# Recommender kernel: the table's last row comes in as a column and is spread by TensorE, and the gather indices are worked out in fewer operations and in another place

## The chip, the cores and the metric

The kernel runs on one core of one Trainium2 chip. The time is the device time of one execution in microseconds (us), the median of several runs. Beside it stands one execution taken by the hardware profiler; all rows come from that one. PE is TensorE, PEld its weight load, DVE is VectorE, ACT is ScalarE, POOL is GpSimd and SP is SyncE. A q behind the name (SPq, ACTq, POOLq) means that engine's sequencer, which also issues DMAs.

## The reference

2048 samples have 13 continuous and 26 categorical fields. Every field becomes an embedding of 64 numbers; all pairwise dot products of the 39 embeddings are appended, and two dense layers with layer norm follow.

```
cont_emb = emb_table[:13][None, :, :] * conts[:, :, None]
cate_emb = emb_table[cates]              # table 12500 x 64, indices may lie past its end
cc    = concatenate([cont_emb, cate_emb], axis=1)             # 2048 x 39 x 64
pairs = einsum('bfd,bgd->bfg', cc, cc)[:, ROWS, COLS]         # 741 pairs
X = concatenate([cont_emb, cate_emb, pairs])                  # 3237 columns
X = relu(layernorm(X @ W1 + b1))                              # 1024
X = relu(layernorm(X @ W2 + b2))                              # 1024
out = sigmoid(X @ Wout + bout)
```

The categorical indices as drawn reach up to 99999, past the table's 12500 rows. Such an index has to give the table's last row.

## The kernel before, in words

**Tiles.** The batch is cut into 16 tiles of 128 samples. For each tile POOL issues 26 indirect DMAs (gathers, lines 520 and 523), one for each categorical field; each brings 128 rows of 64 numbers into `xb`, one row to each partition. They form four groups (`GROUPS`: 8, 6, 6 and 6 gathers). PE transposes a group when it has landed (line 577), ACT rounds it to the high part (line 794), DVE takes the low part (line 1122), and PE multiplies the group with W1 in three products per K tile and half (lines 553 to 555). `xb` has one buffer: a gather of the next tile waits until the same group of this tile was transposed. From tile 2 on, the gathers also wait at a few places (`progress`) for PE's later steps of the tile before, and in group 2's first for all the transposes of the tile before. Layer 2 follows when layer 1 has been done for all tiles; h1 goes over DRAM in between.

**Tile 0's gathers.** The table with its last row repeated (`table`, a copy in DRAM, `table_scratch` in rows) is not there yet when tile 0 begins. So the first three groups of tile 0 (20 gathers, line 520) read the input table itself with a bounds check: an index past the end writes nothing. For these, ACT first fills `xb` with the table's last row (`fill`, line 874, one copy for each group), and the first gather waits for the first fill and for the first 20 columns of indices (`idx_done`). The last row comes to `last_row`, all 128 partitions, by one DMA in which each partition reads the same 256 bytes (line 407). The fourth group and all later tiles read `table` (line 523), after its four copies, its last rows and the rest of the indices are there.

**Indices.** `index_chain` (lines 1058 to 1064) does four DVE operations: int to float, the offset for negative indices, its addition, and the lower and upper bound. It runs for 20 columns and then, after `rows_in`, for the other 396.

**W1.** SP loads W1 in pieces of 512 KB, four in flight (`IN_FLIGHT`, line 438): first four pieces for "V", the product of the first 13 table rows with W1's continuous part (line 636; the 64-row piece goes to `h_row`), then the K tiles into `raw_lo`. ACT rounds a K tile (line 862) and DVE takes its low part `w_lo` from two SBUF operands (line 1138). V needs `vbd`, which DVE builds from the transposed first 13 rows (`eT`, from `e13`, line 626); the small products `ee` between these rows go over PE (line 629) to `ee_bc`.

**Order.** Each engine's order is the order of the code. PE's is the lists FIRST, SECOND and STEADY.

Of the kernel before, what the change touches and what calls it, by code (L numbers as in the profile page):

```python
# [136 lines left out]
def build(nc, conts, cates, emb, W1, b1, g1, be1, W2, b2, g2, be2, Wout, bout, rows, out):  # L137
# [3 lines left out]
    with ExitStack() as memory:  # L141
# [3 lines left out]
        def sem(name):  # L145
            return memory.enter_context(nc.semaphore(name))
# [37 lines left out]
        last_row = sb("last_row", [P, DIM])  # L184
        ee_bc = sb("ee_bc", [P, NN])
# [52 lines left out]
        last_row_in = sem("last_row_in")  # L238
# [15 lines left out]
        vbd_ready = sem("vbd_ready")  # L254
        s_ready = sem("s_ready")
# [61 lines left out]
        def stands_alone(eng):  # L317


            eng.sem_inc(passed, 1)  # L320

# [83 lines left out]
        def _(sp):  # L405
            sp.dma_start(e13[:, 0, :], emb[0:CONT, :]).then_inc(e13_in, 16)
            sp.dma_start(last_row[:, :], emb[VOCAB - 1:VOCAB, :].to_broadcast([P, DIM])).then_inc(last_row_in, 16)
            sp.dma_start(e13[:, 1, :], emb[0:CONT, :]).then_inc(e13_in, 16)
# [20 lines left out]
            sp.dma_start(raw_lo[EK + FT][PART - 1:PART, :], b1.unsqueeze(0)).then_inc(b1_in, 16)  # L429
            for s, row in feature_tiles():  # L430
                loads.append((raw_lo[EK + s][:, :], W1[row:row + P, :], w1_in[EK + s]))
            for n, (to, of, landed) in enumerate(loads):
                if n == 2 * IN_FLIGHT:
                    sp.wait_ge(last_row_in, 16)
                    sp.dma_start(table[VOCAB:VOCAB + P, :], last_row[:, :]).then_inc(last_rows_in, 16)
# [114 lines left out]
        def _(pe):  # L550
# [73 lines left out]
            pe.wait_ge(ident_ready, 2)  # L624
            pe.wait_ge(e13_in, 32)
# [3 lines left out]
            nc.tensor.matmul(tr[:, 1, 0:NN], ones, ee, start=True, stop=True).then_inc(s_ready, 1)  # L629
# [12 lines left out]
            for n in V_FIRST:  # L642
                v_product(n)
# [133 lines left out]
        def _(act):  # L777
# [8 lines left out]
            act.dma_start(rows_sb[:, :], rows).then_inc(rows_in, 16)  # L786
            act.dma_start(conts_sb[:, :], conts.rearrange("(p x) f -> p (x f)", x=TILES)).then_inc(conts_in, 16)
# [82 lines left out]
            def fill(g):  # L870
# [3 lines left out]
                nc.scalar.copy(to, last_row[:, :].unsqueeze(1).to_broadcast([P, 2 * (b - a), DIM])).then_inc(filled, 1)  # L874

            act.wait_ge(last_row_in, 16)
            for g in range(NG - 1):
                fill(g)
            w1_hi_parts(0, 1, 2, 3, 4, 5)
# [151 lines left out]
        def _(dve):  # L1031
# [14 lines left out]
            def indices(x, par):  # L1046

                dve.wait_ge(idx_step, 8)
# [5 lines left out]
            dve.wait_ge(cates_in, 16)  # L1054
            def index_chain(n, a, b, to, most, count=idx_step):

                f, s = cates_f[:, a:b], shift[:, a:b]
                nc.vector.tensor_copy(f, cates_sb[:, a:b]).then_inc(idx_step, 1)
                dve.wait_ge(idx_step, n + 1)
                TS(s, f, 0.0, float(VOCAB), ALU.is_lt, ALU.mult).then_inc(idx_step, 1)  # L1060
                dve.wait_ge(idx_step, n + 2)
                TT(f, f, s, ALU.add).then_inc(idx_step, 1)
                dve.wait_ge(idx_step, n + 3)
                TS(to.bitcast(I32), f, 0.0, most, ALU.max, ALU.min).then_inc(count, 1)

            bounded = 2 * GROUPS[NG - 1][0]
            index_chain(0, 0, bounded, idx[:, 0, 0:bounded], float(VOCAB), idx_done)
            dve.wait_ge(rows_in, 16)
            nc.vector.tensor_copy(limit[:, :], rows_sb[:, :]).then_inc(idx_step, 1)
            index_chain(4, bounded, TILES * CATE, idx_all[:, bounded:TILES * CATE], limit[:, 0:1])  # L1070
            dve.wait_ge(idx_step, 8)
            dve.sem_inc(idx_done, 1)
# [4 lines left out]
            step(nc.vector.memset(feats[:, CONT_AT + CONT + 1:PACKED], 0.0))  # L1077
# [396 lines left out]
```

## Time and profile before

| | us |
|---|---|
| median of 3 runs | 770.68 (769.99 to 771.81) |
| the profiled execution, its own time | 770.79 |
| its span | 769.3 |
| PE busy | 727.8 (95%) |
| DVE busy | 582.9 (76%) |
| ACT busy | 515.9 (67%) |
| POOL busy | 474.0 (62%) |

The profiled execution's time is 1.5 us more than its span, and 0.11 us more than the median. Busy shares are means over stages with different limits: an engine with 62% can set the pace of a stage if its next instruction can never start earlier. The chain that ended last (the page's fourth part) gives PE 47% of the span, POOL 27% and "issue" 15%; most of that issue time lies between POOL's gathers.

### The profile page before, as it was taken

The numbers are of one execution on the slowest core, as the hardware profiler recorded it, in microseconds if no ns is written. First come the engines' busy times: TensorE is split into PE (matmuls) and PEld (weight loads), VectorE is DVE, ScalarE is ACT, GpSimd is POOL, SyncE is SP. The second block draws the span as 40 slices with busy tenths as digits, with TensorE's granted clock in tenths as the row PEclk, the third lists the DMA queues.
The fourth block names the chain that finished last, engine by engine and source line by source line (L and its number), as shares of the span: only waits on it lengthen the run. The fifth ranks groups of instructions, "written<-read, shape, count | busy, mean of one in ns | idle before, by whom it ended". The sixth has DMA issues, their size and how long they took to land.

```text
span 769.3 us, 11972 instructions
## 1 busy us (share of the span) xinstructions
PE 727.8 (95%) x3583; PEld 593.4 (77%) x3583; DVE 582.9 (76%) x1735; ACT 515.9 (67%) x977; POOL 474.0 (62%) x450
## 2 busy tenths in 40 slices
PE   5888899999999999999999999999999999999995
PEld 1556678888888878778887787878878888888884
DVE  7577988887888878778787787878786556566568
ACT  4687886877868768686776768768675545535541
POOL 5777777777777777777777777777000443433431
PEclk9999999999999999999999999999999999999998
DMA  8960112111111111111111011113462101101000
GB/s 318 366 236 25 28 52 55 28 54 35 45 54 26 52 26 53 53 26 53 27 53 53 26 53 26 53 27 105 168 223 80 55 29 55 55 27 55 27 1 0
DMA packets 26645, 53.51 MB, mean 70 GB/s; under 512 B 10964, under 2 KB 11272, under 8 KB 26555
## 3 DMA queue, kind: packets, MB, share of 16 engines
q1 hardware_dynamic: 10570, 31.29, 11.7%
q0 software_dynamic: 13312, 13.20, 6.7%
q10 hardware_dynamic: 2736, 8.71, 2.9%
q8 instruction: 12, 0.20, 0.1%
q14 instruction: 15, 0.11, 0.1%
HBM read 45.20 MB, written 11.63 MB: 74 GB/s over the span
## 4 chain that ended last, share of the span: by engine, by line
PE 47%; POOL 27%; issue 15%; DVE 6%; DMA 2%; ACT 2%; POOLq 0%; SPq 0%; ACTq 0%; DVEq 0%
POOL xb L523 26%; PE acc L553 14%; PE acc L554 13%; PE acc L555 13%; PE gr L619 1%; PE tr L619 1%; PE gr L721 1%; PE tr L721 1%; DMA xb<-in_L_rec_emb_table,idx_all 1%; PE tr L577 1%; ACT g_move L807 1%; DMA h_scratch<-h_row 1%; DVE w_lo L1138 1%; DVE g_still L1130 1%; DVE dots L1204 1%
## 5 line engine op out<-in xcount | busy, mean ns | idle before, releaser
L523 POOL DMA_INDIRECT xb<-table_scratch,idx_all x396 | 384.8, 972 | 120.7 <-issue 120.1
L553 PE MATMUL acc<-w_hi,x_hl 128*128 128x512 f32 x416 | 171.6, 412 | 5.7 <-DVE x_hl L1122 5.6
L555 PE MATMUL acc<-w_hi,x_hl 128*128 128x512 f32 x416 | 164.4, 395 | 0.0
L554 PE MATMUL acc<-w_lo,x_hl 128*128 128x512 f32 x416 | 164.0, 394 | 0.0
L537 POOL TENSOR_TENSOR raw_lo<-raw_lo,raw_hi 128x1024 f32<-128x1024 f32 x14 | 33.5, 2391 | 146.4 <-ACT raw_lo L1004 146.4
L553 PE MATMUL acc<-w_hi 128*128 128x512 f32 x256 | 100.9, 394 | 0.0
L555 PE MATMUL acc<-w_hi,w_lo 128*128 128x512 f32 x256 | 99.7, 389 | 0.0
L801 ACT CAST g_still<-x_hl 64x384 fp32r<-64x384 f32 (+1 forms) x128 | 98.0, 766 | 2.5
L554 PE MATMUL acc<-w_lo,w_hi 128*128 128x512 f32 x256 | 99.7, 389 | 0.0
L553 PEld LDWEIGHTS acc<-w_hi,x_hl 128*128 128x128 f32 x416 | 79.5, 191 | 20.9 <-issue 4.5
L555 PEld LDWEIGHTS acc<-w_hi,x_hl 128*128 128x128 f32 x416 | 79.1, 190 | 18.2
L554 PEld LDWEIGHTS acc<-w_lo,x_hl 128*128 128x128 f32 x416 | 79.4, 191 | 13.1
L553 PE MATMUL acc<-w_hi,f_slots 128*128 128x512 f32 x192 | 77.9, 406 | 0.9 <-DVE f_slots L1184 0.9
L555 PE MATMUL acc<-w_hi,f_slots 128*128 128x512 f32 x192 | 75.0, 391 | 0.0
L554 PE MATMUL acc<-w_lo,f_slots 128*128 128x512 f32 x192 | 74.9, 390 | 0.0
L1371 DVE TENSOR_TENSOR w_lo<-raw_lo,w_hi 128x256 fp32r<-128x256 f32 x64 | 34.6, 557 | 50.7 <-ACT w_hi L996 50.6
L807 ACT ACTIVATE g_move<-x_hl 64x384 fp32r<-64x384 f32 (+1 forms) x128 | 70.3, 549 | 1.5
L807 ACT CAST g_move<-x_hl 64x384 fp32r<-64x384 f32 (+1 forms) x128 | 69.0, 539 | 1.9
L843 ACT ACTIVATE st<-st 128x1 f32<-128x1 f32 x32 | 6.5, 203 | 77.6 <-DVE st L1228 77.6
L555 PEld LDWEIGHTS acc<-w_hi,w_lo 128*128 128x128 f32 x256 | 48.0, 188 | 10.0
L553 PEld LDWEIGHTS acc<-w_hi 128*128 128x128 f32 x256 | 48.1, 188 | 9.5
L554 PEld LDWEIGHTS acc<-w_lo,w_hi 128*128 128x128 f32 x256 | 48.1, 188 | 9.4
(121 smaller groups left out, 1300.1 us busy)
## 6 DMA issues: line engine op xcount, KB each, us to landing
raw_lo<-in_L_rec_W SPq DMA_DIRECT2D x26, 512.0 KB, 5.5
h_scratch<-h_row ACTq DMA_DIRECT2D x16, 512.0 KB, 2.9
raw_hi<-h_scratch SPq DMA_DIRECT2D x16, 512.0 KB, 3.3
xb<-table_scratch,idx_all POOLq DMA_INDIRECT x396, 2.4
table_scratch<-in_L_rec_emb_table SPq DMA_DIRECT2D x4, 781.2 KB, 7.2
raw_hi<-in_L_rec_W SPq DMA_DIRECT2D x6, 512.0 KB, 5.8
raw_hi<-in_L_rec_b SPq DMA_DIRECT2D x1, 512.0 KB, 3.9
raw_hi<-in_L_rec_ln_g SPq DMA_DIRECT2D x1, 512.0 KB, 4.9
```

The costliest lines, as they stand in the source:

```text
L523: done = nc.gpsimd.indirect_dma_start(out=to, out_offset=None, in_=table, in_offset=at_row)
L537: nc.gpsimd.tensor_tensor(a2[par][:, :], n2[par][:, :], g2_bc, ALU.mult).then_inc(a2_mul, 1)
L553: nc.tensor.matmul(o, a, w, start=first, stop=False)
L554: nc.tensor.matmul(o, a, v, start=False, stop=False)
L555: return nc.tensor.matmul(o, b, w, start=False, stop=last)
L577: last = nc.tensor.transpose(t_bank(g)[:, (kt - a) * P:(kt - a + 1) * P], xb[:, kt * P:(kt + 1) * P], ident[:, :])
L619: last = nc.tensor.matmul(to, g_still[:, SAMPLES * j:SAMPLES * (j + 1), :].rearrange("p s f -> p (s f)"), g_move[:, :, j:P:P // SAMPLES], ...
L721: last = nc.tensor.transpose(t[:, k // 4, (k % 4) * P:(k % 4 + 1) * P], h1[par][:, k * P:(k + 1) * P], ident[:, :])
L801: nc.scalar.copy(still_to(0, a, b, of), still_from(a, b, of))
L807: last = nc.scalar.mul(to, x_hi, 2.0) if m % 2 else nc.scalar.copy(to, x_hi)
L1130: last = TT(still_to(1, a, b, of), still_psum(g, of), still_from(a, b, of).bitcast(F32), ALU.subtract)
L1371: TT(y_lo[:, par, part, :], y[:, part, :], y_hi[:, par, part, :].bitcast(F32), ALU.subtract).then_inc(y_split, 1)
```

## The change

The last row arrives as a column of 64 numbers (`last_col`, one to each of 64 partitions, 4 bytes each) by the first DMA on SP. PE transposes it, broadcast over 128 columns, against the identity: the result in PSUM is the last row in all 128 partitions. ACT's fills read that PSUM bank, and a fourth copy puts it into `last_row` for the table in DRAM. The second copy of `e13` moves from SP's queue to ACT's; `rows`, `conts` and `b1` move on SP behind the first four W1 pieces. DVE does its five memsets first, then the first 20 columns of indices in two operations (`wrapped`, which reads the integers directly; the upper bound goes, since the gathers check it, and the lower becomes a bound ahead of the addition). The other 396 columns stand behind the setup of V. PE's product for `ee_bc` stands behind V's first piece.

```diff
         @block.sync
+            with nc.allow_non_contiguous_dma(reason="a row to the partitions"):
+                sp.dma_start(last_col[:, :], emb[VOCAB - 1:VOCAB, :].rearrange("o d -> d o")).then_inc(last_col_in, 16)
             sp.dma_start(e13[:, 0, :], emb[0:CONT, :]).then_inc(e13_in, 16)
-            sp.dma_start(last_row[:, :], emb[VOCAB - 1:VOCAB, :].to_broadcast([P, DIM])).then_inc(last_row_in, 16)
-            sp.dma_start(e13[:, 1, :], emb[0:CONT, :]).then_inc(e13_in, 16)
...
-            sp.dma_start(raw_lo[EK + FT][PART - 1:PART, :], b1.unsqueeze(0)).then_inc(b1_in, 16)
             for n, (to, of, landed) in enumerate(loads):
+                if n == IN_FLIGHT:
+                    sp.dma_start(rows_sb[:, :], rows).then_inc(rows_in, 16)
+                    sp.dma_start(conts_sb[:, :], conts.rearrange("(p x) f -> p (x f)", x=TILES)).then_inc(conts_in, 16)
+                    sp.dma_start(raw_lo[EK + FT][PART - 1:PART, :], b1.unsqueeze(0)).then_inc(b1_in, 16)
                 if n == 2 * IN_FLIGHT:
-                    sp.wait_ge(last_row_in, 16)
+                    sp.wait_ge(last_row_done, 1)
...
         @block.tensor
             pe.wait_ge(ident_ready, 2)
+            pe.wait_ge(last_col_in, 16)
+            nc.tensor.transpose(last_psum(), last_col[:, :].to_broadcast([DIM, P]),
+                                ident[0:DIM, 0:DIM]).then_inc(last_spread, 1)
             pe.wait_ge(e13_in, 32)
...
             pe.wait_ge(vbd_ready, 1)
-            nc.tensor.matmul(tr[:, 1, 0:NN], ones, ee, start=True, stop=True).then_inc(s_ready, 1)
-            for n in V_FIRST:
+            v_product(V_FIRST[0])
+            pe.wait_ge(ee_ready, 1)
+            nc.tensor.matmul(tr[:, 1, 0:NN], ones, ee, start=True, stop=True).then_inc(s_ready, 1)
+            for n in V_FIRST[1:]:
                 v_product(n)
...
         @block.scalar
             act.dma_start(cates_sb, cates.rearrange("(p x) f -> p (x f)", x=TILES)).then_inc(cates_in, 16)
-            act.dma_start(rows_sb[:, :], rows).then_inc(rows_in, 16)
-            act.dma_start(conts_sb[:, :], conts.rearrange("(p x) f -> p (x f)", x=TILES)).then_inc(conts_in, 16)
+            act.dma_start(e13[:, 1, :], emb[0:CONT, :]).then_inc(e13_in, 16)
...
-                nc.scalar.copy(to, last_row[:, :].unsqueeze(1).to_broadcast([P, 2 * (b - a), DIM])).then_inc(filled, 1)
-            act.wait_ge(last_row_in, 16)
+                nc.scalar.copy(to, last_psum().unsqueeze(1).to_broadcast([P, 2 * (b - a), DIM])).then_inc(filled, 1)
+            act.wait_ge(last_spread, 1)
             for g in range(NG - 1):
                 fill(g)
+            nc.scalar.copy(last_row[:, :], last_psum()).then_inc(last_row_done, 1)
...
         @block.vector
+            def wrapped(n, a, b, to):
+                x, s = cates_sb[:, a:b], shift[:, a:b]
+                TS(s, x, 0.0, float(VOCAB), ALU.is_lt, ALU.mult).then_inc(idx_step, 1)
+                dve.wait_ge(idx_step, n + 1)
+                return STT(to, x, -float(VOCAB), s, ALU.max, ALU.add)
+            bounded = 2 * GROUPS[NG - 1][0]
+            dve.wait_ge(cates_in, 16)
+            wrapped(0, 0, bounded, idx[:, 0, 0:bounded].bitcast(I32)).then_inc(idx_done, 1)
             dve.wait_ge(eT_ready, 1)
...
+            dve.wait_ge(rows_in, 16)
+            nc.vector.tensor_copy(limit[:, :], rows_sb[:, :]).then_inc(idx_step, 1)
+            rest = slice(bounded, TILES * CATE)
+            wrapped(2, bounded, TILES * CATE, cates_f[:, rest]).then_inc(idx_step, 1)
+            dve.wait_ge(idx_step, 4)
+            TS(idx_all[:, rest].bitcast(I32), cates_f[:, rest], limit[:, 0:1], None, ALU.min).then_inc(idx_step, 1)
```

On DVE, at the start of the program, this stands before the first copy of `eT` (from `tr`) in the kernel before; the names in brackets are the semaphores waited for.

```order
L1058 CAST spare<-spare 128x20 [waits cates_in]
L1060 TENSOR_SCALAR spare<-spare 128x20 [waits idx_step]
L1062 TENSOR_TENSOR spare<-spare 128x20 [waits idx_step]
L1064 TENSOR_SCALAR idx_all<-spare 128x20 [waits idx_step]
L1069 CAST limit<-rows_sb 128x1 [waits rows_in]
L1058 CAST spare<-spare 128x396
L1060 TENSOR_SCALAR spare<-spare 128x396 [waits idx_step]
L1062 TENSOR_TENSOR spare<-spare 128x396 [waits idx_step]
L1064 TENSOR_SCALAR idx_all<-spare,limit 128x396 [waits idx_step]
L1073 MEMSET dots 128x64 [waits idx_step]
```

And this is the start of DVE's order in the changed kernel.

```order
L1070 MEMSET dots 128x64
L1071 MEMSET dots 128x91
L1072 MEMSET spare 64x128
L1073 MEMSET feats 128x1
L1074 MEMSET feats 128x13
L1079 TENSOR_SCALAR spare<-spare 128x20 [waits cates_in]
L1081 SCALAR_TENSOR_TENSOR idx_all<-spare 128x20 [waits idx_step]
L1087 COPY spare<-tr 128x13 [waits eT_ready]
L1091 COPY dots<-spare 64x7 [waits setup]
```

Of the nine operations for `limit` and the indices two are left at the head. Four stand further down, right ahead of `ee_bc`, still on DVE, as this piece of the changed kernel shows.

```order
L1103 CAST g_move<-dots 128x128
L1119 CAST limit<-rows_sb 128x1 [waits rows_in]
L1079 TENSOR_SCALAR spare<-spare 128x396
L1081 SCALAR_TENSOR_TENSOR spare<-spare 128x396 [waits idx_step]
L1123 TENSOR_SCALAR idx_all<-spare,limit 128x396 [waits idx_step]
L1128 COPY ee_bc<-tr 128x78 [waits idx_step,setup,s_ready]
L1129 TENSOR_SCALAR g_still<-dots 64x128x6
L1131 MEMSET g_still 64x128x6
L1154 TENSOR_TENSOR w_lo<-raw_lo,w_hi 128x1024 [waits w1_rounded]
```

So whatever holds `rows_in` back now holds `ee_bc`, the end of the setup and the first `w_lo`. On SP the start of the program reads so before:

```order
L406 DMA spare<-in_L_rec_emb_table 13x64
L407 DMA last_row<-in_L_rec_emb_table 128x64
L408 DMA spare<-in_L_rec_emb_table 13x64
L429 DMA raw_lo<-in_L_rec_b 1x1024
L438 DMA h_row<-in_L_rec_W 64x1024
L438 DMA raw_hi<-in_L_rec_W 128x1024 x3
L438 DMA raw_lo<-in_L_rec_W 128x1024 [waits v_rows_in6]
```

and so in the changed kernel:

```order
L415 DMA last_col<-in_L_rec_emb_table 64x1
L416 DMA spare<-in_L_rec_emb_table 13x64
L449 DMA h_row<-in_L_rec_W 64x1024
L449 DMA raw_hi<-in_L_rec_W 128x1024 x3
L441 DMA rows_sb<-feature_rows 128x1
L442 DMA conts_sb<-in_r_conts 128x208
L443 DMA raw_lo<-in_L_rec_b 1x1024
L449 DMA raw_lo<-in_L_rec_W 128x1024 [waits v_rows_in6]
```

Two DMAs fewer stand ahead of the first W1 piece, and three small ones stand behind the fourth.

## Rows read from the trace of the kernel before

**Rows 1.** POOL's waits, whole run: line, waited for, us in total, times, longest.

```profile
POOL xb L523 <- issue: 120.1, 394, 0.3
POOL xb L520 <- ACT xb L874: 4.8, 1, 4.8
```

**Rows 2.** Windows of one tile: stretch, length, PE, PEld, DVE, ACT, POOL busy, PEclk, DMA share, GB/s.

```profile
164.79:196.84 32.05, 32.05 (x168) 26.85 (x166) 26.61 (x89) 24.71 (x45) 24.43 (x26) 1.00 0.15 44
293.88:327.09 33.21, 32.26 (x168) 26.79 (x167) 26.54 (x89) 24.70 (x45) 25.29 (x27) 1.00 0.14 41
```

**Rows 3.** Timeline, POOL's last gather and PE's transposes: start, us, engine, line, operation, [idle before].

```profile
86.01 0.49 PE L577 MATMUL gr<-ident,xb 128*128 128x128 f32 x3
94.97 0.94 POOL L523 DMA_INDIRECT xb<-table_scratch,idx_all  x1 [0.30 <-issue]
309.30 0.55 PE L577 MATMUL gr<-ident,xb 128*128 128x128 f32 x3 [0.95 <-DMA xb<-table_scratch,idx_all]
538.12 0.95 POOL L523 DMA_INDIRECT xb<-table_scratch,idx_all  x1 [0.30 <-issue]
```

**Rows 4.** Timeline of the start, all engines.

```profile
0.75 0.45 SPq L406 DMA_DIRECT2D spare<-in_L_rec_emb_table  x1
2.15 1.28 ACT L874 ACT_TABLE_LOAD   x1 [2.15 <-issue]
2.40 0.57 SPq L438 DMA_DIRECT2D h_row<-in_L_rec_W  x1
3.29 0.18 DVE L1058 CAST spare<-spare 128x20 f32<-128x20 int32 x1 [3.29 <-DMA spare<-in_r_cates]
4.77 1.44 ACT L874 COPY xb<-last_row 128x512 f32<-128x512 f32 x3 [1.33 <-DMA last_row<-in_L_rec_emb_table]
5.22 0.25 PE L626 MATMUL tr<-ident,spare 13*128 13x13 f32 x1 [5.22 <-DMA spare<-in_L_rec_emb_table]
6.32 1.17 POOL L520 DMA_INDIRECT xb<-in_L_rec_emb_table,idx_all  x1 [4.83 <-ACT xb L874]
7.80 1.00 POOL L520 DMA_INDIRECT xb<-in_L_rec_emb_table,idx_all  x1 [0.31 <-issue]
23.44 0.59 ACT L794 CAST x_hl<-tr 128x512 fp32r<-128x512 f32 x1 [3.38 <-PE tr L577]
```

**Rows 5.** Line 874: durations in ns, least, median, greatest, with its forms.

```profile
L874 ACT COPY xb<-last_row x3: 507/508/618, 4.8 to 5.7; 128x384 f32<-128x384 f32 x2, 128x512 f32<-128x512 f32 x1
```

**Rows 6.** DMA issues: engine, operation and count, KB each, us from issue to landing.

```profile
spare<-in_r_cates ACTq DMA_DIRECT2D x1, 208.0 KB, 2.5
last_row<-in_L_rec_emb_table SPq DMA_DIRECT2D x1, 32.0 KB, 3.5
rows_sb<-feature_rows ACTq DMA_DIRECT2D x1, 0.5 KB, 3.8
out<-conts_sb SPq DMA_DIRECT2D x1, 8.0 KB, 1.4
```

**Rows 7.** Timeline: DVE's w_lo and POOL's gathers beside it.

```profile
14.31 1.29 POOL L520 DMA_INDIRECT xb<-in_L_rec_emb_table,idx_all  x1 [0.30 <-issue]
25.00 1.23 DVE L1138 TENSOR_TENSOR w_lo<-raw_lo,w_hi 128x1024 fp32r<-128x1024 f32 x1 [0.25 <-ACT w_hi L862]
25.16 1.95 POOL L520 DMA_INDIRECT xb<-in_L_rec_emb_table,idx_all  x1 [0.30 <-issue]
37.68 1.99 POOL L523 DMA_INDIRECT xb<-table_scratch,idx_all  x1 [0.30 <-issue]
```

**Rows 8.** Windows as in Rows 2, around tile 0's first products.

```profile
21.50:22.70 1.20, 0.18 (x1) 0.00 (x0) 0.00 (x0) 0.00 (x0) 0.90 (x2) 1.00 0.22 84
25.90:29.20 3.30, 3.30 (x9) 2.57 (x8) 3.19 (x9) 3.24 (x6) 2.69 (x3) 0.50 0.46 151
```

**Rows 9.** Timeline: SP's load behind the last table copy, and tile 0's first table gather.

```profile
29.41 0.33 SPq L438 DMA_DIRECT2D raw_hi<-in_L_rec_W  x1
33.91 0.96 POOL L523 DMA_INDIRECT xb<-table_scratch,idx_all  x1 [0.30 <-issue]
```

More of the change, by code:

```diff
@@ L184, in build @@
         last_row = sb("last_row", [P, DIM])
+        last_col = sb("last_col", [DIM, 1])
         ee_bc = sb("ee_bc", [P, NN])
@@ L237, in build @@
         rows_in = sem("rows_in")
-        last_row_in = sem("last_row_in")
+        last_col_in = sem("last_col_in")
+        last_spread = sem("last_spread")
+        last_row_done = sem("last_row_done")
         filled = sem("filled")
@@ L254, in build @@
         vbd_ready = sem("vbd_ready")
+        ee_ready = sem("ee_ready")
         s_ready = sem("s_ready")
@@ L320, in stands_alone, with last_psum @@
             eng.sem_inc(passed, 1)
+        def last_psum():
+            return gr[:, 0, 0:DIM]
         def t_bank(g):
@@ L1046, in indices @@
             def indices(x, par):
-                dve.wait_ge(idx_step, 8)
+                dve.wait_ge(idx_step, 5)
                 nc.vector.tensor_copy(idx[:, par, :].unsqueeze(1),
@@ L1051, in indices @@
                                       ).then_inc(idx_done, 1)
[L1054 to L1072, printed above, removed]
             step(nc.vector.memset(parts[:, 128:192], 0.0))
@@ L1083, in _ @@
             nc.vector.tensor_copy(vflat[0:DIM, 0::hop], eT[0:DIM, 0::2])
-            nc.vector.tensor_copy(vflat[DIM:P, 1::hop], eT[DIM:P, 1::2])
+            nc.vector.tensor_copy(vflat[DIM:P, 1::hop], eT[DIM:P, 1::2]).then_inc(vbd_ready, 1)
             for i in range(CONT - 1):
                 last = TS(ee[:, nn_at(i):nn_at(i + 1)], eT[0:DIM, i + 1:CONT], eT[0:DIM, i:i + 1], None, ALU.mult)
-            last.then_inc(vbd_ready, 1)
+            last.then_inc(ee_ready, 1)
             nc.vector.tensor_copy(e_cols[0:DIM, 0:CONT], eT[0:DIM, :])
@@ L1109, in _ @@
             step(constant_columns(4))
+            dve.wait_ge(rows_in, 16)
[4 more added lines that the diff above has]
+            TS(idx_all[:, rest].bitcast(I32), cates_f[:, rest], limit[:, 0:1], None, ALU.min).then_inc(idx_step, 1)
+            dve.wait_ge(idx_step, 5)
+            dve.sem_inc(idx_done, 1)
             dve.wait_ge(s_ready, 1)
```

## The prediction

> **What bounds the kernel now.** I read four views, in this order. First POOL's waits over the whole run: apart from the wait for the first fill (4.8 us), the gathers stand 0.3 us apart 394 times for line 523, and never wait for another engine longer than that [rows 1]. The reader is to see a queue that never dries up: 416 gathers, the first at 6.32 us and the last at 538.12 us [rows 3, 4], which is 1.28 us each. Second, windows of one tile for PE. Early on, a tile costs PE 32.05 us, all of it busy; later it costs 33.21 us, of which 32.26 are busy [rows 2]. So PE alone would do a tile in 32.0 us and POOL sets 33.2. Third, the timeline of PE's transposes: at 309.30 us PE stood idle 0.95 us for a gather [rows 3]. PE starts behind POOL, gains some 1.1 us a tile, and from the middle of layer 1 on waits for each tile's last gathers. What follows the last gather at 538.12 us does not depend on how the first tiles went. Fourth, the timeline of the start. The first gather waits for ACT's first fill, which waits for `last_row` [rows 4].
>
> So the whole of layer 1 hangs on one moment, the start of the first gather. A microsecond there is a microsecond at the end, as long as two things hold: PE stays near enough to POOL that no gather waits for `xb`, and the gathers themselves take as long as before. For the first: the gather at 94.97 us (tile 2's 15th) waits for all of tile 1's transposes, and these were over at 86.01 + 0.49 = 86.5 us [rows 3], so PE may come 8.5 us late there before POOL notices.
>
> **The column and the fill.** Before, `last_row` was issued at about 1.26 and landed 3.5 us later [rows 6]; ACT's fills start at 4.77 [rows 4], the first takes 0.62 [rows 5] and ends at 5.39; the gather starts 0.93 later, at 6.32.
> Now `last_col` is first on SP and is issued where `e13` was, at 0.75 [rows 4]. Its landing is not in the trace. The first DMA of ACT's queue, with 208 KB, took 2.5 us; a store of 8 KB at the quiet end took 1.4; `rows`, also pieces of 4 bytes but behind another DMA in its queue, took 3.8 [rows 6]. Bounds 1.4 and 3.8; I take 2.5, since `last_col` has the same place in its queue as the cates DMA at the same moment, which gives 3.25.
> PE's transpose of it: line 626, of 13 columns, ran 0.25 us [rows 4]; three of 128 columns ran 0.49 [rows 3]. Between these I take 0.33, and 0.05 on either side for the semaphores: ACT starts at 3.68. Its table load ends at 2.15 + 1.28 = 3.43 before, and 0.45 earlier with one DMA less on its queue, so it is ready. The fill reads PSUM instead of SBUF; ACT's copy of 512 columns out of PSUM took 0.59 [rows 4], so 0.62 stays: the fill ends at 4.30 instead of 5.39, 1.09 us earlier.
> The indices must be there too: cates land at 3.29 as before, and two operations of 0.18 with a gap give 3.68 [rows 4]. Ahead of the fill, so cutting four operations to two is worth nothing, but it is what would bound a still earlier fill. The memsets ahead of them are short and end before 3.29.
> The first gather took 1.17 us, the second 1.00 [rows 4]; DVE was in its 396-column operations during the first. These are gone from there. I take 0.1 of the 0.17. Sum: -1.09 - 0.1 = -1.2 us.
> Both ends: with 3.8 us the column lands at 4.55, and the gather starts some 0.2 later than before. With 1.4 the indices at 3.68 bound it: 3.68 + 0.93 = 4.61, which is -1.7, with the 0.17 nearly -1.9.
>
> By the Trainium skill, DMA: Bandwidth & Descriptors, section Specifications, a piece under 512 bytes is written by read-modify-write, and the column is made of the smallest pieces there are. That rule speaks against the change and is the reason to keep the rival of the late column; no row of before has such a DMA alone in its queue.
>
> **What moves on the queues.** SP reaches the first W1 piece after two DMAs instead of four: `h_row` was issued at 2.40 [rows 4], now at about 1.65, so all of W1 is some 0.75 earlier. Behind the fourth piece three small issues of about 0.45 each end at some 5.1, and the next issue there waits for `h_row`'s landing, near 5.8: hidden. `rows` now queues behind 1.75 MB on the same queue, and I expect it at 10 to 10.5 us. DVE reaches its wait for it at about 9.7, so it may stand up to 0.8 us; queued behind are the other indices (some 1.6 us), `ee_bc`, the end of the setup and all `w_lo`. Setup would end near 13.7, as before (13.5). Those who wait are PE's transposes of group 0, not before 21.6, and tile 0's fourth group of gathers, at 32.7; both have 8 us and more of cover. The table copies: SP's load behind the last of them went out at 29.41, the gather that needs them at 33.91 [rows 9]: 4.5 us of cover, less 0.5 if POOL gains more than SP. All these I cost at nothing.
>
> **PE and the clock.** V's first piece can go at about 5.9 instead of 10.3, so V's products are over earlier and PE stands longer before group 0 lands. Before, it stood for most of 21.50 to 22.70, and soon after, from 25.90 to 29.20, the granted clock was 0.50, the level of 1.2 GHz [rows 8]. A longer stand may make that stretch longer. A product in it starts every 0.43 us instead of 0.23, and at worst all 24 of tile 0's first K tiles run so, where about 8 did: 16 x 0.2 = 3.2 us. That is less than the 8.5 us of cover, and PE then meets POOL three tiles later (3.2 / 1.1), still within layer 1: nothing at the end.
>
> **How long the gathers take.** The gather at 25.16 took 1.95 us; DVE's `w_lo` had begun at 25.00 and ran 1.23. One at 37.68 took 1.99, one at 14.31 took 1.29 [rows 7], where the usual is 0.94 to 1.00. This is the one thing that makes POOL slower, and it hangs on where in a gather a `w_lo` begins. These three cost 0.95 + 1.05 + 0.29 = 2.3 us over the usual. With POOL and DVE moved against each other it could be nothing (-2.3) or three times the greatest (3.15, +0.9). I take 0, because the `w_lo` at 25.00 starts behind group 0's landing and thus moves with the gathers; but it is the largest uncertainty.
> The Trainium skill (SBUF — State Buffer, section SBUF: two separate sides) says that a DVE operation with two SBUF inputs and a GpSimd operation that reads SBUF exclude each other for the whole instruction. The rows of 25 us agree: the gather ended 0.9 us after the `w_lo` did, about its own length. By this rule alone no total follows, only that the phase decides.
>
> **Sum.** 770.79 - 1.2 = 769.6 for the profiled execution; it stood 0.11 above the median, so against the runs' median 770.68 - 1.2 = 769.5 us. A change below 0.2%, 1.5 us, is about what a measurement of this kernel cannot tell from none.
>
> **The rivals.**
> A, the column is slow. For it: `rows`, also in pieces of 4 bytes, took 3.8 us [rows 6]. Against: it stood behind 208 KB, the column behind nothing. The first gather stays at 6.3 to 6.5: 770.7. The change then doesn't do what it says.
> B, everything turns out well. For it: the column's 256 bytes should need less than 208 KB did, and the losses beside `w_lo` have more to fall than to rise. The first gather at 4.7 to 4.9, -1.6, and one of the three losses gone, -0.9: 768.2.
> C, the gathers pay it back, and this is the one on the other side. Place: beside `w_lo` between 12 and 82 us. The wait for `rows` and the new place of the indices shift the start of the `w_lo` series, while the gathers come 1.2 earlier. Price: the three losses at their greatest (+0.9) and three more of 1.05 (+3.15), so -1.2 + 4.0 = +2.8: 773.5. It decides slower from three such further losses on ((1.54 + 1.2) / 1.05 = 2.6). Against: outside those, gathers run at about 1.02 beside a row of `w_lo`.
> D, PE is the bound after all. If PE's clock stays down and the cover is less than I read, up to 3.2 - 1.2 = +2.0: 772.7. Against: rows 1, where POOL waited for nobody.
>
> **How the numbers follow.** Forecast 0.57 (own range 768.9 to 770.2), A 0.13, B 0.20, C 0.07, D 0.03. Faster by over 0.2% means below 769.14: all of B and about 0.18 of the forecast's own spread, 0.38. Slower by over 0.2%, above 772.2: C and D where they come whole, 0.07. The rest, 0.55, is the same. The range reaches into B and past A: 768.0 to 771.1.
>
> **What would show it.** Right: ACT's first fill from PSUM at 3.5 to 3.8, the first gather at 5.1 to 5.3 and 1.0 to 1.1 long, the last gather 0.8 to 1.7 before 538.1, POOL's waits all at 0.3, PE at 0.5 clock in tile 0 at least as long as before. The step on the column is wrong if PE's first transpose comes after 4 us; that on the gathers' length if the last gather moved by another amount than the first; that on PE's cover if POOL shows a wait for PE above 0.3.

## The result

The changed kernel takes 767.32 us (median of 10 runs, 766.11 to 770.61), the kernel before on the same chip 770.89 us (10 runs, 769.81 to 775.47). The ratio is 0.9953, 95% interval 0.9935 to 0.9971: 3.6 us faster, between 2.2 and 5.0. The forecast was 769.5 with a range of 768.0 to 771.1. So the prediction was wrong: the time lies below the range, and the gain is three times the 1.2 us of the forecast. A gain of over 0.2% had been given a chance of 0.38.

The profiled execution of the changed kernel took 769.86 us (span 768.1), 2.5 us above its own median. A second profiled execution of the same kernel took 768.02. Between single executions there is thus as much spread as there is gain, and below I set ratios over several runs beside rows, never rows alone. A ratio need not be the quotient of the two medians beside it; the two differ by up to 0.0016.

The start, in the timeline of the changed kernel (start, us, engine, line, operation, [idle before]):

```profile
0.75 0.57 SPq L415 DMA_DIRECT2D last_col<-in_L_rec_emb_table  x1
3.38 0.18 DVE L1079 TENSOR_SCALAR spare<-spare 128x20 f32<-128x20 int32 x1 [2.17 <-DMA spare<-in_r_cates]
3.66 0.34 PE L637 MATMUL gr<-ident,last_col 64*128 64x64 f32 x1 [3.66 <-DMA last_col<-in_L_rec_emb_table]
4.03 1.35 ACT L889 COPY xb<-gr 128x512 f32<-128x512 f32 x3 [0.89 <-PE gr L637]
5.55 1.17 POOL L531 DMA_INDIRECT xb<-in_L_rec_emb_table,idx_all  x1 [4.06 <-ACT xb L889]
10.92 0.15 DVE L1119 CAST limit<-rows_sb 128x1 f32<-128x1 int32 x1 [2.51 <-DMA rows_sb<-feature_rows]
20.77 0.63 PE L588 MATMUL tr<-ident,xb 128*128 128x128 f32 x4 [3.13 <-DMA xb<-in_L_rec_emb_table,idx_all]
23.31 1.78 POOL L531 DMA_INDIRECT xb<-in_L_rec_emb_table,idx_all  x1 [0.30 <-issue]
```

Its DMA issues (KB each, us from issue to landing):

```profile
last_col<-in_L_rec_emb_table SPq DMA_DIRECT2D x1, 0.2 KB, 2.8
rows_sb<-feature_rows SPq DMA_DIRECT2D x1, 0.5 KB, 6.8
```

The column lands and is spread at 3.66, the fill starts at 4.03 instead of 4.77 and the first gather at 5.55 instead of 6.32 [rows 4]: 0.77 earlier, where I had summed 1.2. The gather beside a `w_lo` is still long (1.78 us), as is one in tile 1 (1.97 us).

The windows of the changed kernel (stretch, length, PE, PEld, DVE, ACT, POOL busy, PEclk, DMA share, GB/s):

```profile
164.79:196.84 32.05, 32.05 (x167) 26.83 (x166) 26.57 (x89) 24.70 (x45) 24.19 (x26) 1.00 0.15 43
292.00:325.00 33.00, 33.00 (x172) 27.56 (x171) 27.28 (x90) 25.03 (x46) 25.22 (x26) 1.00 0.15 42
21.50:25.00 3.50, 2.11 (x5) 1.76 (x6) 3.21 (x4) 3.49 (x4) 2.89 (x3) 0.51 1.18 445
25.00:30.00 5.00, 5.00 (x16) 3.92 (x16) 3.38 (x16) 2.58 (x5) 3.78 (x5) 0.66 0.82 269
```

PE still needs 32.05 us a tile, as in [rows 2]. About 292 us, where it already waited before, it is still fully busy; it first waits for a gather in the middle of layer 1 at 340 us, instead of at 276. (In the second executions of both it was 308 and 376, so this varies from one to the next.) Its granted clock is low earlier than before [rows 8]: PE stood 3.13 us ahead of the transposes at 20.77, and between 21.5 and 25.0 the grant was 0.51, about the lower of its two levels (1.2 GHz), where the kernel before had 1.00 in the same stretch. In the next 5 us it was 0.66 in both. POOL's waits are as they were:

```profile
POOL xb L534 <- issue: 119.8, 393, 0.3
POOL xb L531 <- ACT xb L889: 4.1, 1, 4.1
```

Its last gather, by the timeline of the changed kernel:

```profile
536.31 0.95 POOL L534 DMA_INDIRECT xb<-table_scratch,idx_all  x1 [0.30 <-issue]
```

That is 1.81 earlier than in [rows 3], of which the first gather explains 0.77. The second execution had its last gather at 534.63, 3.49 earlier, with the first at 5.42. What follows the last gather took 232.7 us before, 233.5 and 233.4 after. So in these executions the gain is made in the gathers, and most of it behind the first.

A word on the theories, since the expectations below use their numbers. T1: PE meets POOL later, and this brings the gain. T2: the first gathers stand differently to the first `w_lo`. T3: one to one with the first gather's start. T4: a matter of the place of things in time. T5: the pair additions of DVE (25 `dots<-h_row` a tile) lengthen the gather that stands beside them. T6: the row read 128 times in the queue disturbs. T7: the gain comes from where the tiles lie in SBUF. A long gather is one of 1.3 us or more; the usual is 0.94.

### The profile page after: what moved, and what is told of

It reads as the page before. It is cut to its first block, busy times and chain, and to the rows that moved or that the text cites. A ratio compares the mean times of both kernels' runs of the same rounds, so it can differ in the third digit from the quotient of the medians.

```text
span 768.1 us, 11973 instructions
## 1 busy us (share of the span) xinstructions
PE 730.5 (95%) x3584; PEld 595.8 (78%) x3584; DVE 582.1 (76%) x1732; ACT 516.1 (67%) x978; POOL 473.0 (62%) x450
## 4 chain that ended last, share of the span: by engine, by line
PE 61%; POOL 17%; issue 10%; DVE 8%; DMA 2%; ACT 1%; SPq 0%; POOLq 0%; ACTq 0%; DVEq 0%
PE acc L564 18%; PE acc L566 17%; PE acc L565 17%; POOL xb L534 17%; PE tr L630 2%; PE gr L630 2%; DVE w_lo L1154 2%; PE tr L588 1%; PE gr L737 1%; PE tr L737 1%; DMA rows_sb<-feature_rows 1%; PE gr L588 1%; DVE g_still L1146 1%; DMA h_scratch<-h_row 1%; DVE dots L1220 1%
```

## The experiments

**The column alone, and the rest alone.** The first kernel is the one before with the column, its transpose, and the fills out of PSUM; the second is the change with `last_row` loaded as before.

```diff
+        last_col = sb("last_col", [DIM, 1])
...
-            sp.dma_start(last_row[:, :], emb[VOCAB - 1:VOCAB, :].to_broadcast([P, DIM])).then_inc(last_row_in, 16)
+                sp.dma_start(last_col[:, :], emb[VOCAB - 1:VOCAB, :].rearrange("o d -> d o")).then_inc(last_col_in, 16)
```

> The kernel before with the column alone (last_col, PE's transpose, fills from PSUM, last_row copied by ACT); indices, V's setup, PE's order, rows, conts and b1 stay as before. Theory 1 (what is gained beyond the earlier first gather comes from PE starting its chase of POOL later, so that more tiles run before the two meet): PE's lag is about as before here, so only the earlier gather counts: first gather at 5.5, gain 0.8 us, ratio 0.999. Theory 2 (the gain beyond the first gather comes from the gathers standing differently to the first w_lo operations, because they start earlier): gain 2 to 3.5 us, ratio 0.9955 to 0.9975.

> The changed kernel without the column: the last row arrives as a broadcast row (second DMA on SP) and the fills read SBUF as before; the rest of the change stays (two index operations, rest of the indices behind V's setup, V's first piece ahead of the ee product, rows, conts and b1 behind four W1 pieces). Theory 1: V's products end early, PE stands longer and runs tile 0 at 1.2 GHz for longer, so PE meets POOL later than in tile 7; the first gather is as before or 0.1 to 0.3 earlier; gain 1.5 to 3 us, ratio 0.996 to 0.998. Theory 2: no gain without the earlier gather, ratio 0.999 to 1.001.

Measured: 767.03 us, ratio 0.9960 (0.9945 to 0.9975), and 770.79, ratio 1.0018 (1.0004 to 1.0031). The whole gain goes with the column's part, in which the reservation of its tile is included. The indices and the queues bring none, and by themselves cost perhaps 1.4 us by the ratio (0.6 by the medians).

**PE made later.** Additional products on PE at the start of tile 2, 18 and 36 of them, in the kernel before.

```diff
+                if isinstance(x, int) and x == 2:
+                    for _ in range(18):
+                        nc.tensor.matmul(acc[par][:, 0, :], w1_hi[:, 0, 0:P], w1_hi[:, 0, 0:HALF],
+                                         start=True, stop=True)
```

> The kernel before with 18 additional PE products of 512 columns (4.1 us of PE work, results discarded) ahead of tile 2's first K tile. Theory 1: 4.1 us more work on PE make the kernel FASTER: PE meets POOL about 6 tiles later, and each tile before that saves some 0.5 us: 1.5 to 3 us less, ratio 0.996 to 0.998; first wait of PE for a gather at tile 11 or later instead of tile 7. Theory 2: no change, or slower if PE was near the bound: ratio 1.000 to 1.005.

> The same with 36 products (8.2 us of PE work). Theory 1: PE no longer meets POOL within layer 1; the saving at the gathers is at its greatest (4 to 5 us at the last gather), but PE's own lag then stands at the end and takes some of it: ratio 0.996 to 1.001. Theory 2: slower by some us, ratio 1.003 to 1.010.

Measured: 770.65, ratio 1.0005 (0.9983 to 1.0026), and 772.58, ratio 1.0017 (0.9997 to 1.0036). T1 falls: a later PE brings nothing. With 36 products POOL has to wait for PE, as its waits in that kernel show:

```profile
POOL xb L523 <- PE tr L591: 4.2, 3, 3.6
```

The wait of 3.6 us is that of tile 3's eighth gather, at 122.05. The transposes of `feats` that it waits for ended at 121.27, where before they ended at 109.61, 9.6 us ahead of that gather. So PE came 11.7 us later there; 8.2 of them are the products, and the rest it was behind already in tile 1.

**The first gather held back, the column kept.** The changed kernel with 3 and with 6 copies on ACT ahead of the fills.

```diff
             act.wait_ge(last_spread, 1)
+            for f in range(3):
+                nc.scalar.copy(xb[:, (20 + f) * DIM:(21 + f) * DIM], last_psum())
```

> The changed kernel with three additional ACT copies of 64 columns (into the part of xb that only the fourth group uses, later overwritten) ahead of the first fill: the first gather starts about 0.7 us later, at 6.2 to 6.3, where it was before the change; all else of the change stays. Theory 3 (one to one): the end moves by what the first gather moves, and the rest of the gain comes from something else that the column brings: 767.3 + 0.7, ratio to before 0.9965. Theory 4 (place in the grid): the sum of the gathers' stretches hangs on how the gathers stand against DVE's two-operand operations, so the 2.8 us beyond the first gather's shift may be lost at once: ratio 0.999 to 1.001, and the stretches over 0.94 us sum to 13 us or more instead of some 10 to 12.

> The same with six copies: the first gather about 1.3 us later than in the changed kernel, which is one gather's period (0.94 + 0.30, or 1.30 in tile 0). Theory 3: 767.3 + 1.3, ratio 0.9975. Theory 4: the gathers stand in the grid as in the changed kernel but one place later, so the gain beyond the shift is kept where the grid decides: ratio 0.997 to 0.998, while e5 is worse than this one although its first gather is earlier.

Measured: 768.6, ratio 0.9982 (0.9968 to 0.9997), with the first gather at 5.79 (6.2 to 6.3 had been meant); and 767.74, ratio 0.9971 (0.9956 to 0.9985), with the first gather at 6.26, within 0.1 us of the profiled execution before. The second keeps 2.2 us of gain with no earlier start than that. T3, which is my prediction's own mechanism, falls as the cause of the main part. For the part that hangs on the start the two runs do not decide: T3 had 0.9965 and 0.9975, just outside the first interval and inside the second, T4 had 0.999 to 1.001 and 0.997 to 0.998, and the two intervals overlap.

**The first gather made to wait for all three fills**, in the kernel before:

```diff
-                        pool.wait_ge(filled, g + 1)
+                        pool.wait_ge(filled, NG - 1)
```

> The kernel before, whose first gather waits for all three fills instead of the first: it starts about 0.8 us later, at 7.1. Theory 3: 770.2 + 0.8, ratio 1.001. Theory 4: not one to one: anything from 0.996 to 1.003, with a different sum of stretches than before's 13.4 us.

Measured: 770.28, ratio 1.0009 (0.9990 to 1.0028). Its first gather started at 6.51 (7.1 had been expected), its last at 538.64. A start 0.2 later than in the profiled execution before shows no effect.

**The pair additions left out.** 24 of the 25 additions of a tile are not computed.

```diff
-                for f in range(CATE - 1):
+                for f in range(CATE - 2, CATE - 1):
```

> The kernel before with one of the 25 DVE additions of cate_pairs for each tile (24 left out, so the features of the categorical pairs are not summed). It tests what the steady stretches are: in the tiles of before where PE waits for gathers, the gather that begins while these additions run takes 1.44 instead of 0.94. Theory 5 (these additions hold the port that POOL needs): that stretch is gone, the sum of stretches falls by 4 to 6 us, ratio 0.992 to 0.995. Rival: the stretch comes from something else at that place (PE's or ACT's work, or the transfer itself), ratio 0.998 to 1.001 and the 1.44 stays.

Measured: 765.01 (median of 6 runs), ratio 0.9925 (0.9910 to 0.9940). T5 holds as a place where time sits. The rows, first of the kernel before, then of this one:

```profile
298.83 0.95 POOL L523 DMA_INDIRECT xb<-table_scratch,idx_all  x1 [0.30 <-issue]
299.62 2.47 DVE L1212 TENSOR_TENSOR dots<-h_row 128x25 f32<-128x25 f32 x25
300.09 1.44 POOL L523 DMA_INDIRECT xb<-table_scratch,idx_all  x1 [0.30 <-issue]
301.83 0.94 POOL L523 DMA_INDIRECT xb<-table_scratch,idx_all  x1 [0.30 <-issue]
```

```profile
298.57 0.94 POOL L523 DMA_INDIRECT xb<-table_scratch,idx_all  x1 [0.30 <-issue]
299.82 0.95 POOL L523 DMA_INDIRECT xb<-table_scratch,idx_all  x1 [0.30 <-issue]
301.07 0.94 POOL L523 DMA_INDIRECT xb<-table_scratch,idx_all  x1 [0.30 <-issue]
302.31 0.94 POOL L523 DMA_INDIRECT xb<-table_scratch,idx_all  x1 [0.30 <-issue]
```

In the kernel before, the additions begin 0.79 us after a gather's start, and the gather that follows takes 1.44 instead of 0.94. Counted over tiles 3 to 15, such long gathers number 10, and each costs 0.5: 5 us of the gathers' time, in a part of the kernel that the prediction did not price. With one addition a tile left there is none, and the last gather starts at 529.32, 8.8 us earlier. The end does not gain as much: after 120 us PE no longer waits for any gather, and its last transposes end 7.4 us behind the last gather's start instead of 4.1. There PE, at 32.05 us a tile, has become the limit.

The Trainium skill (SBUF — State Buffer, section SBUF: two separate sides) says that a DVE operation with two SBUF inputs and a GpSimd operation that reads SBUF exclude each other on a shared port, and that whichever starts first has it for its whole instruction. The first half agrees with these rows and with more below: the gather is late beside the additions and not without them.

The single additions show why it happens in one tile and not in the next. In 19 profiled executions (all but that of this kernel) there are 181 cases, in tiles 3 to 15, in which the additions began 0.74 us or more behind a gather's start. In 81 of them the next gather was long, and in all 81 the sixth addition began 105 to 113 ns behind the fifth, as in an undisturbed series. In 87 cases the sixth began 131 to 163 ns behind the fifth, and in all 87 the gather was not long. So one of the two is held up: the fifth addition for some 0.04 us, or the gather for 0.5. (In the other 13 neither was; most of these gathers started well away from the fifth addition.) The fifth addition, 128x21, of the tile above and of a tile with a short gather (shown further down):

```profile
L1212 DVE TENSOR_TENSOR dots<-h_row 128x21 f32<-128x21 f32 x1 | 0.2, 195 | 0.0
L1213 DVE TENSOR_TENSOR dots<-h_row 128x21 f32<-128x21 f32 x1 | 0.2, 211 | 0.0
```

In all 168 of these cases the gather starts 0.43 to 0.50 us behind the first addition, and the fifth begins at about 0.45, so a few hundredths of a microsecond can decide. That a loser waits for the winner's whole instruction is not what these times show: 0.04 us is far less than a gather.

**The tile reserved, and nothing else; and the column with the row's DMA kept.** The first is the kernel before with the column's tile allocated and never used. By the order of allocation, in units of 32 bytes, this moves `ee_bc`, `ident`, `small`, `st`, `g1_col` and `be1_col` by 32 bytes in each partition, and nothing else.

```diff
         last_row = sb("last_row", [P, DIM])
+        last_col = sb("last_col", [DIM, 1])
```

> The kernel before with only the new tile last_col reserved (never used), so that every tile allocated after it lies where it does in the changed kernel. Theory 7 (the gain is one of addresses, not of the column): ratio 0.996. All other theories: 1.000.

> The column alone as in e1 (fills from PSUM), but last_row still comes by the broadcast DMA as well, third on SP, and ACT's fourth copy is gone. Theory 6 (the gain comes from the 128-fold read of one row no longer standing in the queues at the start, which moves the W1 pieces and by them every w_lo): the gain is lost, ratio 0.999 to 1.001, although the first gather starts at 5.5 as in e1. Rival (the gain comes from when the fills and the first gather are): ratio 0.996 as e1.

Measured: 768.68, ratio 0.9959 (0.9942 to 0.9976), and 767.89, ratio 0.9947 (0.9931 to 0.9964). The first has no instruction more, less or elsewhere than the kernel before, and has 3.2 us of gain (2.9 by the medians): T7 holds. T6 falls by the second, which has the 128-fold read in its queue.

**Both kernels again, one execution each.**

> The kernel before once more, for a second profile of it. If the first profile is typical: first gather at 6.3, stretches over 0.94 us (1.00 for line 520) of 13.4 us in all, PE's first wait for a gather in tile 7. If each execution takes its own way: first gather near 5.7, as in the profiles of e3, e4 and e8, whose start is that of before, and a sum of stretches other than 13.4 by a us or more.

> The changed kernel once more, for a second profile. Its first profile was of an execution of 769.86 us, 2.5 above its median. If the time is the sum of first gather, base length and stretches: a run near 767.3 has a sum of stretches near 10 us instead of 12.5, with the first gather again at 5.5.

Measured: 771.67 and 768.02. The groups of the gathers' line between 100 and 530 us (count | busy, mean ns | idle before), first of the two executions of the kernel before:

```profile
L523 POOL DMA_INDIRECT xb<-table_scratch,idx_all x339 | 326.8, 964 | 103.3 <-issue 102.7 <-PE tr L619 0.3 <-PE tr L577 0.3
```

```profile
L523 POOL DMA_INDIRECT xb<-table_scratch,idx_all x340 | 328.1, 965 | 103.6 <-issue 100.9 <-PE tr L577 1.8 <-PE gr L599 0.6
```

Then of the changed kernel's two executions:

```profile
L534 POOL DMA_INDIRECT xb<-table_scratch,idx_all x340 | 327.3, 963 | 103.6 <-issue 102.7 <-PE gr L610 0.3 <-PE tr L630 0.3
```

```profile
L534 POOL DMA_INDIRECT xb<-table_scratch,idx_all x342 | 327.4, 957 | 104.3 <-issue 102.2 <-PE tr L588 1.8 <-PE tr L630 0.3
```

And of the kernel before with the reservation alone:

```profile
L524 POOL DMA_INDIRECT xb<-table_scratch,idx_all x341 | 326.7, 958 | 103.9 <-issue 100.9 <-PE tr L578 1.2 <-PE gr L600 0.6
```

7 ns less a gather over the 338 gathers of tiles 3 to 15 is 2.4 us. But the changed kernel's first execution stands at 963, next to the kernel before: a single execution does not tell the kernels apart by this number either. Summed over tiles 3 to 15, the time above 0.94 us a gather is 8.2 and 8.6 us before, 7.2 and 5.1 in the changed kernel and 6.2 with the reservation alone.

**Which tile, and is it the place at all?** Six versions, the first the changed kernel with `last_col` allocated last, so that no other tile moves; the others the kernel before with unused reservations of 32 bytes.

```diff
 e13:         be1_col = sb("be1_col", [P, K2])
+e13:         last_col = sb("last_col", [DIM, 1])
+e14:         pad_a = sb("pad_a", [DIM, 1])
+e14:         pad_b = sb("pad_b", [DIM, 1])
+e16:         pad_a = sb("pad_a", [DIM, 1])
              ee_bc = sb("ee_bc", [P, NN])
+e15:         pad_a = sb("pad_a", [DIM, 1])
+e16:         pad_b = sb("pad_b", [DIM, 1])
              ident = sb("ident", [P, P])
+e17:         pad_a = sb("pad_a", [DIM, 1])
              small = sb("small", [P, 4 * 4])
...
+e18:         pad_a = sb("pad_a", [DIM, 1])
              st = sb("st", [P, 8])
```

> The changed kernel with all of its instructions, but the column's tile reserved last instead of ahead of the pair embeddings ee_bc, so that no other tile moves against the kernel before. T7 (the gain is one of where the tiles behind the reservation lie): 0.998 to 1.001 of the kernel before, 769.3 to 771.5 us; the first gather starts 0.2 to 0.8 us earlier and nothing else is left. Its rival T2 (the column and the earlier gathers bring it): 0.995 to 0.997, as the changed kernel has it.

> The kernel before with two unused 32-byte reservations ahead of ee_bc instead of one: the same five tiles and ee_bc move, by 64 bytes. If it is the place within 64 bytes that counts: 0.999 to 1.001, the sum of stretches in tiles 3 to 15 at 7 to 9 us. If any move away from the old addresses brings it (the distance to the other tiles): 0.995 to 0.997 and 4 to 6 us.

> The kernel before with one unused 32-byte reservation behind ee_bc and ahead of the identity: ident, small, st, g1_col and be1_col move by 32 bytes, ee_bc stays. If ee_bc's place decides (VectorE reads it in every tile for the continuous features): 0.999 to 1.001. If one of the small tiles' places decides (the sums and the statistics that VectorE writes, the identity that TensorE reads): 0.995 to 0.997.

> The kernel before with one unused 32-byte reservation ahead of ee_bc and a second behind it: ee_bc moves by 32 bytes, the tiles behind it by 64. The mirror of the run beside it: if ee_bc's place within 64 bytes decides, 0.995 to 0.997; if the small tiles' decide, 0.999 to 1.001.

> The kernel before with one unused 32-byte reservation behind the identity: small, st, g1_col and be1_col move by 32 bytes, ee_bc and the identity stay. What the three moved versions with a ratio below 1 have in common is that the identity and everything behind it left its old address. If the identity's place decides (TensorE reads it for every transpose, VectorE does not): 0.999 to 1.001. If that of the sums and statistics behind it does: 0.995 to 0.998.

> The kernel before with one unused 32-byte reservation behind small: only st, g1_col and be1_col move. If nothing but the two-column statistics of the layer norms has moved, they are used after layer 1 alone, so that the stretches of the gathers can't change by them: 0.999 to 1.001. A ratio of 0.995 to 0.998 here too would say that no single tile's place decides, and that the old layout, or the program as it lies in memory, is one of the slower ones.

Measured, each median of 12 runs, with the kernel before at 770.64 for the first four and 771.03 for the last two; beside them the long gathers of tiles 3 to 15 in the one profiled execution of each:

| kernel | moved against before | median | ratio (95%) | long gathers |
|---|---|---|---|---|
| e13 | nothing; all of the change's instructions | 769.75 | 0.9997 (0.9981 to 1.0013) | 4 |
| e14 | `ee_bc` and all behind it by 64 | 767.90 | 0.9980 (0.9963 to 0.9998) | 4 |
| e15 | `ident` and all behind it by 32 | 768.31 | 0.9975 (0.9959 to 0.9992) | 6 |
| e16 | `ee_bc` by 32, the rest by 64 | 767.95 | 0.9964 (0.9946 to 0.9983) | 1 |
| e17 | `small` and all behind it by 32 | 770.82 | 1.0008 (0.9992 to 1.0024) | 9 |
| e18 | `st` and all behind it by 32 | 769.50 | 0.9988 (0.9971 to 1.0005) | 4 |

The first row answers what the change itself is worth when no tile moves: 0.2 us, between 1.5 faster and 1.0 slower (0.9 faster by the medians). Its first gather started at 5.40, 0.9 earlier than before, so even my 1.2 is inside this interval, and so is nothing. T2, which had 0.995 to 0.997 here, falls.

The place within 64 bytes does not decide: e14 keeps it for every tile, and e16 for all but `ee_bc`, and both are faster. `ee_bc` does not decide: e15 leaves it where it was. What e14, e15, e16 and the reservation alone have in common, and e17 lacks, is that the identity left its old address. The same line runs through all versions that do the full work: in the nine with a moved identity the interval lies below 1 (its upper end is at most 0.9998), in the seven without it reaches 1 or more. That is an elimination and no proof; in none of them did the identity move alone. The intervals of e15 and e17 just touch at 0.9992, e18 stands between the two, and no instruction that reads the identity got shorter: the transposes in groups of `tr<-ident,xb` took a mean of 272 and 278 ns in two executions of the kernel before and 278 and 272 in two of the changed one.

The rows show where the layouts differ, though not why. Of the 181 cases told above, 75 are in the kernel before (two executions), e17, and four that leave the tiles in place (e2, e3, e4, e7), and in 55 of them the next gather was long. In the ten profiled executions with a moved identity it was 19 of 86. The layout goes with who wins the port, then. But e13 and e18, with the identity in its place, had 7 of 20, so the address is not the only thing that weighs on this; and the groups were chosen after the counts were seen. In e13's profiled execution the last gather even started at 533.83, 4.3 us earlier than before, and its time was still 769.35: of this gain the end kept little. An example, of the reservation alone, with nearly the same start as above (0.81) and a gather that is not held up:

```profile
431.36 0.94 POOL L524 DMA_INDIRECT xb<-table_scratch,idx_all  x1 [0.30 <-issue]
432.17 2.44 DVE L1213 TENSOR_TENSOR dots<-h_row 128x25 f32<-128x25 f32 x25
432.61 0.94 POOL L524 DMA_INDIRECT xb<-table_scratch,idx_all  x1 [0.30 <-issue]
433.85 0.97 POOL L524 DMA_INDIRECT xb<-table_scratch,idx_all  x1 [0.30 <-issue]
```

and one of e17, as slow as before:

```profile
396.74 0.95 POOL L524 DMA_INDIRECT xb<-table_scratch,idx_all  x1 [0.30 <-issue]
397.53 2.47 DVE L1213 TENSOR_TENSOR dots<-h_row 128x25 f32<-128x25 f32 x25
397.99 1.45 POOL L524 DMA_INDIRECT xb<-table_scratch,idx_all  x1 [0.30 <-issue]
399.74 0.94 POOL L524 DMA_INDIRECT xb<-table_scratch,idx_all  x1 [0.30 <-issue]
```

What e13's end lost came behind the gathers. From the last gather's start to the end of the span it took 231.1 to 232.6 us in 16 of the 20 profiled executions, and 237.6, 234.4, 233.7 and 234.8 in e8, e10, e13 and e14. Only in these four was the granted clock below 1.00 between 540 and 580 us (0.66 to 0.91 in stretches of 5 us, between the two levels). Ahead of it PE had stood 1.96 to 3.12 us before the last tile's `feats` transposes; in the others it stood 1.14 to 2.06. So an execution can lose 1 to 4 us behind the last gather, whatever the gathers did.

## Why the prediction was wrong, point by point

- **What bounds the kernel: right for these two kernels.** After the first, no gather waited for another engine longer than 0.3 us. Time from the last gather to the end stayed within 0.9 us in both kernels; in four of the experiments it did not (see above), and in e8 PE was the limit.
- **The column and the fill: right in mechanism, too large.** The landing I took at 2.5 us was 2.8 by the DMA rows, and PE began at 3.66 instead of 3.30. The rest of the chain took what I had summed (0.37 to the fill for 0.38, then 1.52 to the gather for 1.55). The first gather's own 1.17 did not shrink by the 0.1 that I had taken. So 0.77 came of 1.2, against this execution of before. Over all executions with the broadcast row the fill began at 4.11 to 4.84, with the column at 3.88 to 4.03, so a typical gain is smaller still. What it is worth at the end is within e13's interval, whose middle is 0.2 us.
- **How long the gathers take: the step that failed.** "I take 0" was wrong by the greater part of the result. I priced only three gathers of tile 0, those of [rows 7]. Together these did not change: in tiles 0 to 2, the time above a gather's usual length (1.00 us for the first 20, then 0.94) is 5.8 us before and 5.8 and 6.3 in the two executions after. The ten long gathers of tiles 3 to 15, beside the pair additions, were in the trace of before (the one at 300.09 lies within the second window of [rows 2]), and I took the 33.2 us of that tile as POOL's own pace, where tiles 4, 5 and 10 of the same execution have their gathers' starts 32.5 to 32.6 us apart. The long ones number 10 and 9 in the two executions before, 6 and 3 after, and 3 with the reservation alone. The last gather moved by 1.81 us where the first moved by 0.77, the sign that the prediction had named for this step. And the gain was no work of the column but of the reservation of its tile: 0.9959 without any of the change's instructions, 0.9997 with all of them and no other tile moved.
- **What moves on the queues: nearly right.** `rows` landed 6.8 us after its issue, DVE waited 2.51 us instead of up to 0.8, and the setup ended at 14.2 instead of 13.7. The changed kernel shows no price for it (0.9953, against 0.9960 for the column alone), but without the column the same edits read 1.0018 (1.0004 to 1.0031), so that a cost of some 1 us, hidden in the changed kernel, is not excluded.
- **PE and the clock: right.** The granted clock was 0.51 in 21.5 to 25.0 (1.00 before) and 0.66 in the next 5 us (as before), and no gather waited for PE longer than 0.3 us. The cover is borne out in size by e4: POOL waited 3.6 us where PE came 11.7 us later, at a gather that had 9.6 us of cover before. The gather for which the prediction read 8.5 us did not wait there.
- **The rivals.** B gave 768.2 and is nearest in time, for a reason that was not its own: it put the first gather at 4.7 to 4.9 and one loss at a `w_lo` gone. A, C and D did not occur: the column landed in 2.8 us, the time fell, and POOL did not wait for PE. That a reservation in SBUF would move the time of other instructions was no rival at all.

What is shown: the gain goes with the reservation and not with the change's instructions. What is argued: that it is made where the additions and the gathers meet; the counts fit it in the sum, but single executions do not follow them (e13). What stays open: why a move of small tiles changes which of the two is held up, and whether it is the identity's. Whether the program itself comes to lie elsewhere in memory with a reservation was not looked at. It wasn't tried to move the identity alone, nor to separate the additions from the gathers in time.

## What to carry to other kernels

A change that adds a tile moves every tile behind it. Where the gain is a few tenths of a per cent, run the kernel before with the reservation alone, and the changed kernel with its tile allocated last: here the first kept 3.2 of 3.6 us and the second 0.2 (its interval reaches from 1.5 faster to 1.0 slower). When the bounding queue runs at a steady pace, look at the longest of its instructions in each tile before taking the pace as given; ten gathers of about 1.44 us among those of 0.94 were worth more than the whole edit at the start. And a gain at the bounding queue ends where the next engine takes over: in e8 the last gather came 8.8 us earlier, the end 5.8 by the ratio.

## What the runs showed of the hardware that was not expected

- 32 bytes more or less ahead of six small tiles changed a kernel of 770 us by 0.4%, with the same instructions (0.9959, 0.9942 to 0.9976).
- A gather beside DVE's additions took 1.44 us instead of 0.94, but in other tiles with nearly the same start (0.79 and 0.81 us) it took 0.94. Either the gather was held up or the fifth addition was (by some 0.04 us), and in none of 181 cases both.
- With the granted clock below 1.00 for some 5 us behind layer 1, the stretch from the last gather to the end was 233.7 to 234.8 us in three executions with the full work (e10, e13, e14), against 231.1 to 232.6 in the others.
- A column of 64 pieces of 4 bytes, first in its queue, landed 2.8 us after its issue (2.6 to 2.8 in seven executions; the broadcast row, second or third in its queue, took 2.8 to 3.6). `rows`, 0.5 KB in pieces of 4 bytes, took 6.8 us behind 1.75 MB on its queue, against 3.8 before.
